# A graph layer and a mixture of experts: two staging buffers, other sets, and old tiles' adds around the last scatter

**Profiler page.** How to read it: one execution, slowest core, us unless ns; L and a number is a source line. 1 busy time by engine, 2 the same in 40 slices (tenths; PEclk the granted TensorE clock), 3 DMA queues, 4 the chain that set the end, 5 groups by cost and what they waited for, 6 DMA issues and landing times.

```text
span 968.6 us, 14805 instructions
## 1 busy us (share of the span) xinstructions
PE 730.7 (75%) x4965; PEld 711.1 (73%) x4965; DVE 441.1 (46%) x1310; ACT 306.2 (32%) x566; POOL 605.7 (63%) x575
## 2 busy tenths in 40 slices
PE   1075868857765888989699599959887388896994
PEld 0075768857755887989689599859887388796994
DVE  6422324213342343646466157654875054472562
ACT  5200100100003223324254034443553145573562
POOL 5477777777747777777777777774225445445222
PEclk9999999999999977969898799987998789999897
DMA  7887784955926767657765764755457645674432
GB/s 211 273 283 206 221 234 128 290 153 163 296 87 177 239 205 235 203 167 260 225 212 166 199 187 149 264 169 170 159 179 172 139 92 101 148 206 78 95 80 33
DMA packets 115742, 175.67 MB, mean 181 GB/s; under 512 B 16024, under 2 KB 91989, under 8 KB 115544
## 3 DMA queue, kind: packets, MB, share of 16 engines
q0 software_dynamic: 35104, 69.22, 28.1%
q1 hardware_dynamic: 56564, 67.20, 23.0%
q10 hardware_dynamic: 24004, 38.39, 12.2%
HBM read 117.41 MB, written 57.29 MB: 180 GB/s over the span
## 4 chain that ended last, share of the span: by engine, by line
PE 33%; DMA 23%; POOL 21%; issue 11%; DVE 7%; ACT 3%; POOLq 1%; DVEq 1%; ACTq 0%; SPq 0%
PE ps_agg L833 15%; DMA G<-xn_d,src_t 13%; POOL G L592 10%; PE ps_o L976 8%; POOL y_d L604 6%; PE ps_h L961 5%; DMA result<-ost,add_i 4%; DMA result<-G,old_i 4%; POOL result L614 3%; PE ps_g L899 1%; ACT hf L757 1%; PE ps_y L890 1%; ACT h_hi L760 1%; DMA xe_int<-in_src 1%; DVE h_lo L1370 1%
## 5 line engine op out<-in xcount | busy, mean ns | idle before, releaser
L592 POOL DMA_INDIRECT G<-xn_d,src_t x416 | 426.2, 1025 | 145.6 <-issue 114.3
L833 PE MATMUL ps_agg<-S,G 128*128 128x48 f32 x1664 | 280.3, 340 | 102.9 <-DMA G<-xn_d,src_t 102.6
L833 PEld LDWEIGHTS ps_agg<-S,G 128*128 128x128 f32 x1664 | 276.3, 260 | 110.9 <-issue 103.9
L757 ACT ACTIVATE hf<-ps_h,b_t 128x256 f32<-128x256 f32 x240 | 100.4, 469 | 280.6 <-PE ps_h L961 226.8
L961 PE MATMUL ps_h<-y_hi,w_hi 128*128 128x256 f32 x480 | 140.6, 293 | 6.4 <-DVE w_lo L1187 4.8
L1370 DVE TENSOR_TENSOR h_lo<-hf,h_hi 128x512 fp32r<-128x512 f32 x120 | 81.1, 690 | 127.7 <-ACT h_hi L760 127.5
L1155 DVE TENSOR_TENSOR S<-iota_w,rel_t 128x192 f32<-128x192 f32 x104 | 36.9, 360 | 221.8 <-PE ps_agg L833 213.5
L961 PE MATMUL ps_h<-y_hi,w_lo 128*128 128x256 f32 x480 | 137.7, 287 | 0.0
L961 PE MATMUL ps_h<-y_lo,w_hi 128*128 128x256 f32 x480 | 137.0, 285 | 0.0
L976 PE MATMUL ps_o<-w_hi,h_hi 128*128 128x256 f32 x480 | 111.6, 317 | 31.3 <-DVE ost L1374 31.2
L604 POOL DMA_INDIRECT y_d<-yr,pos_i x50 | 66.5, 1329 | 72.6 <-DVEq L1269 41.0
(11 more groups left out here) (168 smaller groups left out, 645.8 us busy)
## 6 DMA issues: line engine op xcount, KB each, us to landing
w_raw<-in_L_ffn_W ACTq DMA_DIRECT2D x36, 1024.0 KB, 6.0
y_d<-fill SPq DMA_DIRECT2D x46, 647.5 KB, 6.8
yg<-y_d SPq DMA_DIRECT2D x32, 259.0 KB
G<-xn_d,src_t POOLq DMA_INDIRECT x416, 3.6
w_raw<-in_L_ffn_W SPq DMA_DIRECT2D x4, 1024.0 KB, 11.3
r_d<-ost SPq DMA_DIRECT2D x15, 256.0 KB, 5.9
G<-r_d SPq DMA_DIRECT2D x15, 256.0 KB, 5.7
x_sb<-in_x SPq DMA_DIRECT2D x5, 560.0 KB
```

The lines of the kernel that those rows point to most:

```text
L592: pool.indirect_dma_start(G[:, k, :], None, xn_d, bass.IndirectOffsetOnAxis(src_t[:, n, c:c + 1], 0)).then_inc(main.gathered[n % NR], 16)
L757: nc.scalar.activation(hf[:, j % 2, m, :], ps_h[:, j % 2, m * T:(m + 1) * T], ACT.Gelu, bias=b1_t[:, e * KH + c:e * KH + c + 1]).then_inc( ...
L833: return nc.tensor.matmul(ps_agg[:, k // GT % 2, m * WIN:(m + 1) * WIN], G[:, k, m * 128:(m + 1) * 128], S[:, k, :], start=start, stop=stop)
```

**Old kernel.**

| | us |
|---|---|
| median of 3 runs | 965.15 (962.25 to 969.58) |
| the profiled execution | 970.37, its span 968.6 |
| TensorE matmul busy | 730.7 (75%) |
| GpSimd busy | 605.7 (63%) |
| VectorE busy | 441.1 (46%) |
| ScalarE busy | 306.2 (32%) |

**Reference program.**

```python
def gnn(x, src, dst, w, weight, bias):              # 3125 nodes, 256 features, 53125 edges sorted by dst
    msgs = (x @ weight)[src] * w[:, None]
    return segment_sum(msgs, dst, 3125) + bias

def ffn(x, Wg, bg, W1, b1, W2, b2):                 # 8 experts, hidden 1024, top 2
    top_w, top_i = top_k(x @ Wg + bg, 2)
    w_dense = (one_hot(top_i, 8) * softmax(top_w)[..., None]).sum(1)
    return sum(w_dense[:, e:e+1] * (gelu(x @ W1[e] + b1[e]) @ W2[e] + b2[e]) for e in range(8))

x = x + gnn(layernorm(x), ...)
x = x + ffn(layernorm(x), ...)
```

**Modification.** The first set grows to 10 blocks, the second shrinks to 7, and the pairs beside the visits, the visits with a chunk's linear layer and the points of the scatters in the stream of gathers follow. A buffer `osw` is added: the bias is written to `ost`, which frees the bank, and the weight goes from `ost` to `osw`, which alone waits for the store or add before. In the loops of the last sweep the weighing comes behind the second half of the next tile's split. GpSimd zeroes the pad rows and adds two pairs of old tiles ahead of the last scatter, and two pairs behind it (before: three pairs, all behind it); the last sweep keeps 7 old tiles instead of 9. `load_old(0)` is issued ahead of the store of its visit, the ranking one step earlier, `place_rows` ahead of `tile_low`, and `sweep_tables` into the last static visit.

```diff
--- before.py
+++ after.py
@@ -5,7 +5,7 @@
 
 PAD_ROWS = 512
 
-CHUNK_BLOCKS = ((4, 3, 2), (4, 4), (4, 2, 2))
+CHUNK_BLOCKS = ((4, 4, 2), (4, 3), (4, 2, 2))
 
 
 class Order:
@@ -150,24 +150,24 @@
         assert COMPLETE[c.index] + pairs_beside(c) <= COMPLETE[d.index]
 
 
-    PAIRS_AT = (3, 3, 3, 3, 3, 2, 2, 2, 2, 3, 2, 2, 1, 0, 0, 0)
+    PAIRS_AT = (3, 3, 4, 3, 2, 2, 2, 2, 2, 2, 1, 2, 1, 0, 0, 0)
     HEAD_U = [U0 + sum(PAIRS_AT[:v]) for v in range(NV + 1)]
     assert HEAD_U[NV] == NP
-    LINEAR_AT = {v: CHUNKS[L0 + n] for n, v in enumerate((3, 5, 9, 11, 13))}
+    LINEAR_AT = {v: CHUNKS[L0 + n] for n, v in enumerate((3, 4, 8, 11, 13))}
     RANK_AT = {v + 1: c for v, c in LINEAR_AT.items()}
     for v, c in LINEAR_AT.items():
         assert HEAD_U[v] >= COMPLETE[c.index]
 
-    SEND_AT = [COMPLETE[c.index] + pairs_beside(c) + 1 for c in CHUNKS[:L0 - 1]] + [U0]
-    SEND_AT += [min(HEAD_U[v] + 2 + PAIRS_AT[v] // 2, NP) for v in RANK_AT]
+    SEND_AT = [COMPLETE[0] + pairs_beside(CHUNKS[0]) + 2] + [U0 - 1] * (L0 - 2) + [U0 + 1]
+    SEND_AT += [min(HEAD_U[v] + PAIRS_AT[v] // 2 + (3 if c in [s.last for s in SETS] else 4), NP) for v, c in RANK_AT.items()]
     assert sorted(SEND_AT) == SEND_AT and SEND_AT[-1] == NP
     FILL_AT = ([2 + e for e in range(X)], [11 + e for e in range(X)])
 
 
 
-    OLD = ([(7, 8), (6, 9), (5, 10)], [(0,), (1, 14), (2, 13), (3, 12), (4, 11)])
+    OLD = ([(7, 8), (6, 9), (5, 10), (4, 11)], [(0,), (1, 14), (2, 13), (3, 12)])
     OLD_AT = {1 + n: tiles for n, tiles in enumerate(OLD[1])}
-    OLD_SPANS = [[(5, 8), (8, 11)], [(0, 5), (11, AHEAD)]]
+    OLD_SPANS = [[(4, 8), (8, 12)], [(0, 4), (12, AHEAD)]]
 
 
     SWEEP = [range(X) if k % 2 == 0 else range(X - 1, -1, -1) for k in range(len(SETS))]
@@ -302,7 +302,7 @@
         yg = sb("yg", [128, TH, WIDE])
         y_hi = sb("y_hi", [128, KD, T], f32r)
         y_lo = sb("y_lo", [128, KD, T], f32r)
-        ost = sb("ost", [128, TH, D])
+        ost, osw = sb("ost", [128, TH, D]), sb("osw", [128, TH, D])
         ge1, ge2 = (sb(n, [128, X, NTR]) for n in ("ge1", "ge2"))
         eq_t, s_t, w_tab, node_tab = (sb(n, [128, NT, TH]) for n in ("eq_t", "s_t", "w_tab", "node_tab"))
         old_i = sb("old_i", [128, AHEAD, TH], i32)
@@ -473,7 +473,7 @@
             def store_result(v):
                 sp.wait_ge(q.weighed, (v + 1) * TH)
                 sp.dma_start(r_d[v * T:(v + 1) * T, :].rearrange("(h p) d -> p h d", p=128),
-                             ost[:, :, :]).then_inc(q.stored, 16)
+                             osw[:, :, :]).then_inc(q.stored, 16)
 
             def load_old(n):
                 for v in sorted(v for tiles in OLD[n] for v in tiles):
@@ -496,12 +496,12 @@
                 if not new_sweep and v < AHEAD:
                     place_free(v + 1)
                     load_tile(first_rows(v + 2))
+                if HEAD_U[v] == NP and HEAD_U[v - 1] < NP:
+                    sp.wait_ge(main.used, RING + NG * GT)
+                    sp.wait_ge(q.stored, v * 16)
+                    load_old(0)
                 if v < AHEAD:
                     store_result(v)
-                if HEAD_U[v] == NP and HEAD_U[v - 1] < NP:
-                    sp.wait_ge(main.used, RING + NG * GT)
-                    sp.wait_ge(q.stored, (v + 1) * 16)
-                    load_old(0)
                 if new_sweep:
                     rows_sent(SETS[(v + 2) // X])
                     place_free(v + 1)
@@ -618,26 +618,29 @@
             olds = []
 
             def add_tile(r):
-                pool.wait_ge(q.ready, (r + 1) * (TH + 1))
+                pool.wait_ge(q.ready, (r + 2) * (TH + 1))
                 pool.sem_inc(s_go, 1)
                 for h in range(TH):
                     pool.indirect_dma_start(out, bass.IndirectOffsetOnAxis(add_i[:, h:h + 1], 0),
-                                            ost[:, h, :], None, compute_op=ALU.add).then_inc(q.added[h], 16)
+                                            osw[:, h, :], None, compute_op=ALU.add).then_inc(q.added[h], 16)
 
             for c, a, z in zip(CHUNKS, [0] + SEND_AT, SEND_AT):
                 gather_pairs(a, z)
+                if c is CHUNKS[-1]:
+                    for h in range(TH):
+                        pool.indirect_dma_start(out, bass.IndirectOffsetOnAxis(pad_i[:, h:h + 1], 0),
+                                                fill[:, h, 0:D], None).then_inc(q.added[h], 16)
+                    pool.wait_ge(s_pads, 16)
+                    for s in SETS[:STILL]:
+                        for d in s.chunks:
+                            pool.wait_ge(ch.stored[d.index], 32)
+                    for h in range(TH):
+                        pool.wait_ge(q.added[h], 16)
+                    for tiles in OLD[0][:2]:
+                        add_old(0, tiles)
                 send(c)
 
-            for h in range(TH):
-                pool.indirect_dma_start(out, bass.IndirectOffsetOnAxis(pad_i[:, h:h + 1], 0),
-                                        fill[:, h, 0:D], None).then_inc(q.added[h], 16)
-            pool.wait_ge(s_pads, 16)
-            for s in SETS[:STILL]:
-                for c in s.chunks:
-                    pool.wait_ge(ch.stored[c.index], 32)
-            for h in range(TH):
-                pool.wait_ge(q.added[h], 16)
-            for tiles in OLD[0]:
+            for tiles in OLD[0][2:]:
                 add_old(0, tiles)
             for c in SETS[STILL].chunks:
                 pool.wait_ge(ch.stored[c.index], 32)
@@ -983,6 +986,7 @@
             transpose_tile(0)
             pe.sem_inc(q.biased, 1)
             pe.sem_inc(q.stored, 16)
+            pe.sem_inc(q.ready, TH + 1)
             pe.sem_inc(q.gelu, 4)
             pe.sem_inc(q.h_split, 2)
             for v in range(NV):
@@ -998,20 +1002,21 @@
                             pe.wait_ge(main.acc, HEAD_U[v] * 2 + 2)
                             for b in range(c.a, c.z):
                                 linear(c, b)
-                        if step == NQ + 1:
+                        late = NQ + 1 if halves[1] else NQ + 2
+                        if step == late:
                             for b in halves[0]:
                                 turn(c, b)
-                        if step == NQ + 2:
+                        if step == late + 1:
                             if halves[1]:
                                 pe.wait_ge(q.y_split, v + 2)
                             for b in halves[1]:
                                 turn(c, b)
                             for b in halves[0]:
                                 gate(c, b)
-                        if step == NQ + 3:
+                        if step == late + 2:
                             for b in halves[1]:
                                 gate(c, b)
-                    if v in RANK_AT and step == 2:
+                    if v in RANK_AT and step == 1:
                         rank(RANK_AT[v])
 
                 pe.wait_ge(s_split1, STEPS * (LOADS[v] + 1))
@@ -1370,27 +1375,35 @@
                 V.tensor_tensor(h_lo[:, js, :], hf[:, j % 2, :, :], h_hi[:, js, :].bitcast(f32),
                                 ALU.subtract).then_inc(q.h_split, 1)
 
-            def bias_and_weigh(g, b2_row, weighed):
+            def with_bias(b2_row):
                 V.tensor_tensor(ost[:, :, :], ps_o[:, :].rearrange("p (h d) -> p h d", h=TH), b2_row.to_broadcast([128, TH, D]), ALU.add).then_inc(q.biased, 1)
+
+            def weigh_tile(g, weighed):
                 dve.wait_ge(q.meta, g * 4 + 4)
                 dve.wait_ge(q.biased, g + 2)
                 for h in range(TH):
-                    V.tensor_scalar(ost[:, h, :], ost[:, h, :], w_tab[:, bass.ds(g, 1), h], None,
+                    V.tensor_scalar(osw[:, h, :], ost[:, h, :], w_tab[:, bass.ds(g, 1), h], None,
                                     ALU.mult).then_inc(weighed, 1)
 
             def results_to_store(v):
                 dve.wait_ge(q.result, v + 1)
+                if v:
+                    dve.wait_ge(q.weighed, v * TH)
+                with_bias(b2_bc[:, VISITS[v]:VISITS[v] + 1, :])
                 dve.wait_ge(q.stored, (v + 1) * 16)
-                bias_and_weigh(v, b2_bc[:, VISITS[v]:VISITS[v] + 1, :], q.weighed)
+                weigh_tile(v, q.weighed)
+
+            def results_in(r):
+                e = dve.value_load(expert_i[0:1, bass.ds(r, 1)], min_val=0, max_val=X - 1)
+                dve.wait_ge(q.result, r + NV)
+                dve.wait_ge(q.ready, (r + 1) * (TH + 1))
+                with_bias(b2_bc[:, bass.ds(e, 1), :])
 
             def results_to_add(r):
-                g = r + AHEAD
-                e = dve.value_load(expert_i[0:1, bass.ds(r, 1)], min_val=0, max_val=X - 1)
-                dve.wait_ge(q.result, g + 1)
                 for h in range(TH):
                     dve.wait_ge(q.added[h], (r + 1) * 16)
-                V.tensor_copy(add_i[:, :], node_tab[:, bass.ds(g, 1), :].rearrange("p a h -> p (a h)")).then_inc(q.ready, 1)
```

(16 more changed lines are left out.)

**Estimate beforehand.** The prediction took the order of GpSimd's serial adds and the DMA queue behind the last scatter as the bound, not TensorE's arithmetic. Its sum was 965 - 31 + 8 + 2 = 944 us, 8 times in 10 between 927 and 962.

**Outcome.** Run time went down by 1.9%.

The kernel after takes 947.98 us (median of 10 runs, 945.63 to 952.11) against 966.3 us before (10 runs). The ratio is 0.9811, with a 95% interval of 0.9776 to 0.9847: faster by 1.9%. The forecast was 944 us, 927 to 962.

What follows compares the result with a forecast made beforehand.

Steps and rivals of the forecast that it cites:

- GpSimd's chain of adds sets the end: Behind the last scatter, the order of GpSimd and the DMA queue sets the end, not TensorE's arithmetic; pairs 13.5 us apart.
- to move a part of it into GpSimd's idle time: Two pairs of old adds and the pad-row zeroing move into GpSimd's 30.0 us wait for the last chunk's positions.
- The prediction's first step: In the last sweep, the second buffer lets the bias go ahead of an add's landing, giving TensorE one tile of slack.
- nearly all of the 31.2 us as saved: TensorE's five waits for its result bank behind the last scatter, longest 16.9 us, nearly all go; counted as 31 us gained.
- 8 us for holding the last scatter: Two pairs need 27 us and old tiles load late, so the last scatter and the sweep's first tile come 8 us later.
- zero for the larger first set: Visits start later by two pairs of gathers, but GpSimd's total of gathers and scatters is unchanged: counted as zero.
- 2 for the table work: Table work moved between the halves of the last visit may cost 2 us.

**Why the prediction was right, and what in it was wrong.**

The direction held and the time was 4 us off (944 forecast, 947.98 measured). The prediction was right that GpSimd's chain of adds sets the end, and that it pays to move a part of it into GpSimd's idle time; the second buffer, which it named first, did not do what it was counted for. That the time came so close is in part luck: more was gained than counted, and more was lost, as the last point below adds up.

The main cause of the 1.9% is that GpSimd's serial chain of adds was started earlier: the zeroing of the pad rows and two pairs of old tiles moved into time in which GpSimd only waited for the positions of the last chunk. With these adds moved alone, one buffer and the old sets, the kernel took 951.25 us, 1.5% less (ratio 0.9849, 0.9774 to 0.9924), and with them moved back behind the scatter in the finished kernel it took 969.9 us, slower than the start (1.0067, 1.0034 to 1.0099). In the traces the time of the last sweep, from its first transposes on TensorE to its last, fell from 215.6 to 190.0 us by the move alone, and rose from 181.2 to 209.6 us when it was undone. The move brings two things along, an earlier load of the old tiles and seven instead of nine of them left in the sweep. That last kernel has both and gains nothing, so neither carries the gain by itself; two pairs moved ahead with nine tiles left in the sweep were not run.

Point by point:

- The prediction's first step was that the second buffer lets the bias, and so TensorE, go ahead of an add's landing; by this and the moved adds together, with no split between them, it took nearly all of the 31.2 us as saved for which TensorE waited for its result bank. For the buffer the step failed: alone it gave 0.3%, not told from zero (0.9968, 0.9931 to 1.0004). It took 25.2 us from the wait for the bank, but 19.7 us came back as a wait for weights (3.5 to 23.2 us): the weighing still waits for the landing of an add, and the split of the next expert's weights stands behind it in VectorE's stream. The page "PSUM — Partial Sum Buffer" of the Trainium skill (section on engine and sequencer instructions) states that VectorE's queue is a strict FIFO; the trace agrees, with 10.8 us in which VectorE stood at the weighing and the split, which needs nothing from it, began after it. So the second buffer decoupled the bank here, and not the engine that empties it.
- About two thirds of the same 31.2 us went without any second buffer: with the old adds moved alone, 10.0 us were left.
- On top of the moved adds the buffer shortens the sweep by 9.0 us (190.2 to 181.2 us) and lengthens the end behind it by 3.2 us (21.3 to 24.5 us), in one execution of each. The timed runs with one and with two buffers (951.63 us, ratio 0.9832, 0.9769 to 0.9895; 947.98 us, ratio 0.9811, 0.9776 to 0.9847) are not told apart. The longer end has a visible source: the weighing of the tile before the last now comes behind the transposes, so its add goes 5.5 us after them (930.53 against 925.02 us; before, 949.04 against 948.13 us, 0.9 us), and the last result, with its bias written from 931.62 us, waits for that landing until 936.29 us. The prediction had no such term.
- It counted 8 us for holding the last scatter behind two pairs of old adds, which it priced at 27 us. From the landing of their load the two pairs kept GpSimd for 19.4 us (712.14 to 731.50 us), since the scatter does not wait for the second pair's landing. Moved alone, the adds bring the scatter 4.7 us and the first tile of the sweep 4.0 us later; put behind the scatter again in the finished kernel, they bring them 9.3 and 8.4 us earlier (731.50 to 722.17 us, 743.84 to 735.40 us). So the 8 us are about what the finished kernel pays, and twice what the move costs by itself.
- It counted zero for the larger first set, since GpSimd's total of gathers and scatters is the same. By the traces the set alone brings the sweep's first tile 5.2 us later, and undoing it in the finished kernel brings it 8.1 us earlier: there the first old add, which waits for the load of the old tiles, starts at 703.81 instead of 712.14 us, and the scatter behind it at 722.63 instead of 731.50 us. What of that reaches the end is open: the times with the sets alone (971.06 us, 1.0027, 0.9991 to 1.0063) and with the old sets put back (945.51 us, 0.9786, 0.9713 to 0.9859) allow a loss of some microseconds and allow none.
- In sum it counted 31 us gained and 10 us lost (8 for the scatter, 2 for the table work, none for the sets or the end). By the traces the sweep gained 34.4 us, and 15.3 us were lost: 11.3 us at the first tile of the sweep and 4.0 us at the end. That is the measured 19.1 us between the spans of the two profiles (968.6 and 949.5 us). Of the 34.4 us, 26.6 are less idle time of TensorE, and 7.8 are less busy time for the same matmuls (180.0 to 172.2 us) at a granted clock of 0.97 instead of 0.91, which the prediction had not counted at all.

Why the adds form one chain can be read from GpSimd's rows: each pair of old tiles starts only when the one before has landed (by the first gap 13.5 us from pair to pair before, 11.5 us after), and before, the first fresh add waited for them, too. In the kernel after it waited for its own tile's weighing, so there the old adds no longer held it. The page "DMA: Bandwidth & Descriptors" of the Trainium skill (section on two DMAs through the same engine) gives the reason for keeping it so: the queue does not order a transfer's writes before a later one's reads, only the completion semaphore does. No run here tried adds without these waits.

The moves of the ranking, of the placing of rows and of the sweep's tables were not run alone, so no run shows the 2 us counted for the tables. The two kernels with one buffer and the moved adds, with and without these moves and the new sets, have ratios of 0.9832 (0.9769 to 0.9895) and 0.9849 (0.9774 to 0.9924), so together they show no effect on the time that is clear of noise.

**What to carry to other kernels.**

Where one engine issues a chain of transfers that must wait for each other, look for its idle stretch ahead of the chain first: starting the chain earlier gave 1.5% here, a second buffer at its end 0.3%, not told from zero. Before adding a buffer, look at the instruction that will still wait: if the critical engine needs something that stands behind it in its engine's stream, the wait comes back there, as 19.7 of 25.2 us did here. After such a change, ask for the waits of the critical engine by releaser and add them up: a name that vanished and another that grew can be the same wait.

**What the runs showed of the hardware that was not expected.**

With the later weighing, the issue of adds meets the split of weights, and in some places gets longer. GpSimd and VectorE in the kernel after:

```profile
787.04 5.16 POOL L624 DMA_INDIRECT result<-osw,add_i  x1 [4.50 <-DVE osw L1385]
...
816.98 1.60 POOL L624 DMA_INDIRECT result<-osw,add_i  x1 [5.85 <-DVE osw L1385]
```

```profile
785.63 0.61 DVE L1385 TENSOR_SCALAR osw<-ost,w_tab 128x256 f32<-128x256 f32 x2
786.15 4.62 DVE L1192 TENSOR_TENSOR w_lo<-w_raw,w_hi 128x1024 fp32r<-128x1024 f32 x4
...
815.94 4.63 DVE L1192 TENSOR_TENSOR w_lo<-w_raw,w_hi 128x1024 fp32r<-128x1024 f32 x4
```

The issue of an add takes 1.55 us as a rule and 5.13 to 5.16 us in four places, and each of the four starts 0.9 us behind the start of a 4.62 us run of splits on VectorE. In the kernel before no add took over 2.04 us, and none of the four kernels with one buffer has an issue of 5 us; the four with two buffers have two to five each. Such a start is not enough, though: a fifth fresh add starts 1.0 us into such a run and takes 1.60 us (816.98 us), and with the buffer alone three of the five that start 0.9 to 1.0 us into one take 1.76 us. The page "SBUF — State Buffer" of the Trainium skill (section on who interferes with whom) states that a VectorE instruction with two inputs in SBUF and a GpSimd instruction that reads SBUF exclude each other on a shared port; the four long issues agree with it, the others inside such runs do not, and no run here separated the two, so it is not shown as the cause.

TensorE also starts slowly after its long wait. Windows of the kernel before, around the 16.9 us wait for the bank (columns: stretch, length, busy us of TensorE, of its weight loads, VectorE, ScalarE and GpSimd, granted clock, DMA share, GB/s):

```profile
760.00:777.00 17.00, 0.22 (x3) 0.00 (x0) 0.80 (x2) 0.00 (x0) 9.47 (x7) 0.58 0.43 53
777.00:786.00 9.00, 8.93 (x52) 8.93 (x53) 3.81 (x11) 1.95 (x4) 5.16 (x4) 0.66 0.37 59
786.00:956.00 170.00, 149.88 (x1198) 147.54 (x1196) 88.91 (x181) 96.96 (x180) 67.93 (x41) 0.96 0.51 114
```

After 17 us with hardly any matmul the granted clock is 0.66 for the next 9 us, a mix of the levels of 1.2 and 2.4 GHz, and 0.96 in the 170 us behind. In the chain that ended last, the 48 matmuls after the wait take 8.66 us before, and 48 of the same kind without a wait ahead of them take 5.75 us after: the wait of 16.9 us cost about 2.9 us more than its length.
